# Feed-forward biases added by TensorE, small loads issued by SyncE, six buffers for the experts' inner rows

### Which function is being tuned?

```python
def bit_linear(x, w, b):          # gate, val (256 -> 1024) and out (1024 -> 256)
    scale_x = 127.0 / clip(max(abs(x), axis=-1), 1e-5)
    x_dq = clip(round(x * scale_x), -128, 127) / scale_x
    gamma_w = clip(mean(abs(w)), 1e-5)
    return x_dq @ (clip(round(w / gamma_w), -1, 1) * gamma_w).T + b

# 1: softmax(layernorm((p @ kv) @ kv.T / 16) * ln_gamma + ln_beta), kv = ctx @ W_k.T + b_k
x = x + tanh(g_xattn[0]) * L0_xattn(layernorm(x), ctx)
# 2: out(silu(gate(x)) * val(x)), each a bit_linear with a bias
x = x + tanh(g_ffn[0]) * L0_ffn(layernorm(x))
# 3: 16-head attention with rotary positions on the context
x = x + tanh(g_xattn[1]) * L1_xattn(layernorm(x), ctx)
# 4: mixture of 8 experts, top 2, capacity 320: relu(buf @ w1 + b1) @ w2 + b2
x = x + tanh(g_ffn[1]) * L1_ffn(layernorm(x))
```

### What does the change do?

Most of ScalarE's small loads go to SyncE's queue, behind x and the three weights. The gate and val biases come as one column array, which GpSimd divides by the weight scale and splits into bf16 parts; TensorE adds them in the feed-forward as a matmul of six rows per bank, scaled by parts of each row's scale, and no bias is broadcast. Silu reads PSUM, and one VectorE operation forms scaled val times gate. ScalarE normalises the first attention's scores, rounds the weights by adding a large constant, and duplicates the context rows; VectorE clamps the rounded weights. The key matmuls at the start move behind the first turned rows. In the experts the inner rows have six buffers for two, the last batch's route weights and scatter numbers come before the first split, the last expert's odd low halves are VectorE's, and GpSimd issues the seventh expert's adds between the eighth's low halves.

```diff
+NPART = 6
 TURN = (0, 2, 1, 3)
+NHR = 6
...
+        def low_done(eng, n):
+            m = n - (NE - 1) * MH
+            if m < 0:
+                eng.wait_ge(g_h, n + 1)
+            elif m % 2 == 0:
+                eng.wait_ge(g_h, (NE - 1) * MH + m // 2 + 1)
+            else:
+                eng.wait_ge(v_hl, m // 2 + 1)
...
+            sp.dma_start(gab, A["ln_gamma"].partition_broadcast(P)).then_inc(d_l, 16)
+            sp.dma_start(beb, A["ln_beta"].partition_broadcast(P)).then_inc(d_l, 16)
+            sp.dma_start(ctx_n[:, :, :], A["ctx"].rearrange("(t p) d -> p t d", p=P)).then_inc(d_r, 16)
+            sp.dma_start(kcos[:, :, :], A["kcos"]).then_inc(d_r, 16)
+            sp.dma_start(ksin[:, :, :], A["ksin"]).then_inc(d_r, 16)
+            sp.dma_start(ident16[:, :], A["ident16"]).then_inc(d_r, 16)
+            sp.dma_start(identb[:, :], A["identb"]).then_inc(d_r, 16)
+            sp.dma_start(gx[:, :], A["g_xattn"].partition_broadcast(P)).then_inc(d_g, 16)
+            sp.dma_start(gf[:, :], A["g_ffn"].partition_broadcast(P)).then_inc(d_g, 16)
...
-            for dst, name in ((gb_b, "gate_b"), (vb_b, "val_b"), (ob_b, "out_b")):
-                sp.dma_start(dst, A[name].partition_broadcast(P)).then_inc(d_gb, 16)
+            sp.dma_start(bcol[:, :], A["gvbT"]).then_inc(d_gb, 16)
+            sp.dma_start(ob_b, A["out_b"].partition_broadcast(P)).then_inc(d_gb, 16)
...
+            def bias_parts():
+                pool.wait_ge(v_thr, 1)
+                pool.wait_ge(d_gb, 32)
+                w = FH // P
+                for k in range(2):
+                    ins = nc.gpsimd.tensor_scalar(bcol[:, k * w:(k + 1) * w], bcol[:, k * w:(k + 1) * w], igw[:, k:k + 1], None,
+                                                  ALU.mult)
+                    link(ins)
+                link(nc.gpsimd.tensor_copy(bpart[:, :, 0], bcol[:, :]))
+                link(nc.gpsimd.tensor_tensor(brest[:, :], bcol[:, :], bpart[:, :, 0], ALU.subtract))
+                link(nc.gpsimd.tensor_copy(bpart[:, :, 1], brest[:, :]))
+                link(nc.gpsimd.tensor_tensor(bpart[:, :, 2], brest[:, :], bpart[:, :, 1], ALU.subtract))
+                link(nc.gpsimd.tensor_copy(bpart[:, :, 3:5], bpart[:, :, 0:2]))
+                nc.gpsimd.tensor_copy(bpart[:, :, 5], bpart[:, :, 0]).then_inc(g_bp, 1)
+            def row_parts(b):
+                pool.wait_ge(v_q, TPB * (b + 1))
+                ts = slice(TPB * b, TPB * b + TPB)
+                link(nc.gpsimd.tensor_copy(rpart[:, ts, 0:3], qs[:, ts].unsqueeze(2).broadcast_to([P, TPB, 3])))
+                link(nc.gpsimd.tensor_tensor(rrest[:, ts], qs[:, ts], rpart[:, ts, 0], ALU.subtract))
+                link(nc.gpsimd.tensor_copy(rpart[:, ts, 3:5], rrest[:, ts].unsqueeze(2).broadcast_to([P, TPB, 2])))
+                nc.gpsimd.tensor_tensor(rpart[:, ts, 5], rrest[:, ts], rpart[:, ts, 3], ALU.subtract).then_inc(g_rp, 1)
...
-            for b in range(1, B):
-                std(1, b)
-                if b == 2:
-                    add_out_bias(0)
-
-            def gate_value(t):
-                pool.wait_ge(a_silu, t + 1)
-                pool.wait_ge(v_gv, 2 * t + 2)
-                nc.gpsimd.tensor_tensor(v_sb[:, t % 2, UD:FH], v_sb[:, t % 2, UD:FH], g_sb[:, t % 2, UD:FH], ALU.mult)\
-                    .then_inc(g_u, 1)
-
-            for s in range(1, NT + 1):
-                gate_value(s - 1)
-                if s == 1:
-                    add_out_bias(1)
-                if s in (2, 4):
-                    add_out_bias(1 + s // 2)
-                if s >= 4 and s % 2 == 0:
-                    std(2, (s - 4) // 2)
+            bias_parts()
+            std(1, 1)
+            row_parts(0)
+            std(1, 2)
+            row_parts(1)
+            std(1, 3)
+            add_out_bias(0)
+            row_parts(2)
+            add_out_bias(1)
+            row_parts(3)
+            add_out_bias(2)
+            add_out_bias(3)
+            for b in range(B - 1):
+                std(2, b)
...
-            for e in range(NE):
+            def hidden_low(n):
+                pool.wait_ge(v_h, n + 1)
+                nc.gpsimd.tensor_tensor(hs[1][:, n % MH, :], hr[:, n % NHR, :], hs[0][:, n % MH, :], ALU.subtract).then_inc(g_h, 1)
+            for e in range(NE - 1):
                 for m in range(MH):
-                    n = e * MH + m
-                    pool.wait_ge(v_h, n + 1)
-                    nc.gpsimd.tensor_tensor(hs[1][:, m, :], hr[:, n % 2, :], hs[0][:, m, :], ALU.subtract)\
-                        .then_inc(g_h, 1)
+                    hidden_low(e * MH + m)
                 if e >= 1:
                     for i in range(3):
                         add_rows(e - 1, i)
             for i in range(3):
+                add_rows(NE - 2, i)
+                hidden_low((NE - 1) * MH + 2 * i)
+            hidden_low((NE - 1) * MH + 6)
...
-            act.dma_start(gx[:, :], A["g_xattn"].partition_broadcast(P)).then_inc(d_g, 16)
-            act.dma_start(gf[:, :], A["g_ffn"].partition_broadcast(P)).then_inc(d_g, 16)
...
+            act.dma_start(bkc[0:DC, :], A["b_k"].rearrange("(p a) -> p a", a=1)).then_inc(d_bk, 16)
+            act.dma_start(bkb, A["b_k"].partition_broadcast(P)).then_inc(d_bk, 16)
...
+            def gates_tanh():
+                act.wait_ge(d_g, 32)
+                A_(tgx[:, :], gx[:, :], ACT.Tanh).then_inc(s_tanh, 1)
+                A_(tgf[:, :], gf[:, :], ACT.Tanh).then_inc(s_tanh, 1)
+            def keys0():
+                act.wait_ge(d_bk, 32)
+                for i in range(2):
+                    act.wait_ge(p_kvT, i + 1)
+                    A_(kvT0[0:DC, 512 * i:512 * i + 512], bank[i][0:DC, :], ACT.Identity, bias=bkc[0:DC, :])\
+                        .then_inc(a_kvT, 1)
...
+            def sim_normed(b):
+                act.wait_ge(v_nb, b + 1)
+                sm = bank[SIM_BANK[b]].rearrange("p (a b) -> p a b", a=TPB)
+                for i in range(TPB):
+                    t = TPB * b + i
+                    ins = A_(y_sb[:, t, :], sm[:, i, :], ACT.Identity, bias=nb2[:, t:t + 1], scale=rstd2[:, t:t + 1])
+                ins.then_inc(a_z, 1)
+            def weight_rounded(i):
+                act.wait_ge(v_thr, 1)
+                act.wait_ge(a_abs, i + 1)
+                A_(wraw[i], wraw[i], ACT.Identity, bias=magic[:, :], scale=igw[:, i:i + 1]).then_inc(a_rw, 1)
...
                 if s < B:
                     rows_turned(s)
+                if s == 1:
+                    keys0()
                 if s >= 1:
                     out_turned(s - 1)
+                if s == 1:
+                    gates_tanh()
+                if s >= 2:
+                    sim_normed(s - 2)
                 if s in (1, 3):
                     weight_mean(s // 2)
             weight_mean(2)
-            act.wait_ge(v_kr, 2)
-            A_(kvr[0], kvdup[:, :, 0, :], ACT.Copy).then_inc(a_kr, 1)
+            sim_normed(B - 1)
+            act.wait_ge(v_ctx, 1)
+            for j in range(2):
+                A_(kvdup[:, :, j, :], ctx_n[:, :, :], ACT.Copy).then_inc(a_dup, 1)
+            A_(kvr[0], ctx_n[:, :, :], ACT.Copy).then_inc(a_kr, 1)
...
             sim_exp(0)
+            weight_rounded(0)
             for u in range(8):
                 unit_high(u)
                 if u >= 1:
                     unit_low(u - 1)
-                if u in (1, 3, 6):
-                    sim_exp({1: 1, 3: 2, 6: 3}[u])
+                if u in (1, 3, 5):
+                    sim_exp({1: 1, 3: 2, 5: 3}[u])
+                if u in (2, 4):
+                    weight_rounded(u // 2)
+                if u == 6:
+                    act.wait_ge(p_b6, 1)
+                    for k in range(2):
+                        A_(bias6[0:NPART, k * FH:(k + 1) * FH], bank[1 + 2 * k][0:NPART, :].bitcast(BF16), ACT.Copy)\
+                            .then_inc(a_b6, 1)
...
+                if s < NT:
+                    act.wait_ge(p_gate, s + 1)
+                    if s >= 2:
+                        act.wait_ge(v_gv, s - 1)
+                    A_(g_sb[:, s % 2, :], gate_ps, ACT.Silu, scale=sgs[:, s:s + 1]).then_inc(a_silu, 1)
+                if s + 2 < NT:
+                    q_turned(s + 2)
                 for u in units_at(s)[0:1]:
...
-                if s < NT:
-                    act.wait_ge(v_gv, 2 * s + 1)
-                    A_(g_sb[:, s % 2, :], g_sb[:, s % 2, :], ACT.Silu).then_inc(a_silu, 1)
+                if 1 <= s <= NT:
+                    t = s - 1
+                    act.wait_ge(v_qs2, t + 1)
+                    A_(v_sb[:, t % 2, :], v_sb[:, t % 2, :], ACT.Identity, bias=magic[:, :], scale=qs2[:, t:t + 1])\
+                        .then_inc(a_rnd, 1)
...
-            def below(i):
+                V.reciprocal(igw[:, :], gw[:, :]).then_inc(v_thr, 1)
+            def ternary(i):
+                dve.wait_ge(a_rw, i + 1)
                 dst = (gtern, vtern, otern)[i].rearrange("p a b -> p (a b)")
```

(205 more changed lines are left out.)

71 lines of the change are left out of this document (21 added, 50 removed).

### What does the profiler show before the change?

The page is one execution under the profiler, slowest core; times in us unless marked ns, Lnnn a source line. Parts: engine busy times, 40 slices in busy tenths (PEclk is TensorE's granted clock), DMA queues, the critical chain, the costliest instruction groups (busy, mean ns, idle before and its releaser), DMA issues.

```text
span 561.0 us, 11696 instructions
## 1 busy us (share of the span) xinstructions
PE 457.6 (82%) x4501; PEld 347.4 (62%) x4506; DVE 416.6 (74%) x953; ACT 263.4 (47%) x590; POOL 228.8 (41%) x236
## 2 busy tenths in 40 slices
PE   4486777576867999989897988988756999999991
PEld 2354544345745777777776877766643777777781
DVE  4079999998635888887998779786643778887860
ACT  0464336564324566655453545554412456666630
POOL 3048232322221232242255222441135288777775
PEclk9996578988878999999998999998787899999997
DMA  8990059000080000000024000100001367676613
GB/s 277 285 344 13 0 164 347 2 1 1 1 259 5 2 2 2 2 2 1 2 62 167 2 2 1 40 22 7 20 20 56 90 188 196 194 199 190 174 20 44
DMA packets 37864, 47.79 MB, mean 85 GB/s; under 512 B 7472, under 2 KB 32944, under 8 KB 37616
## 3 DMA queue, kind: packets, MB, share of 16 engines
q1 hardware_dynamic: 29728, 41.05, 22.6%
q0 software_dynamic: 4224, 4.79, 5.4%
q10 hardware_dynamic: 3856, 1.18, 0.9%
HBM read 41.18 MB, written 8.55 MB: 89 GB/s over the span
## 4 chain that ended last, share of the span: by engine, by line
PE 45%; DVE 32%; issue 8%; ACT 5%; ACTq 3%; POOL 3%; another core or an unknown queue 1%; DMA 1%; POOLq 0%; DVEq 0%
PE psum L1763 9%; PE psum L1508 6%; PE psum L1776 6%; PE psum L1599 3%; DVE lw L1025 3%; DVE lw L980 2%; PE psum L1559 2%; PE psum L1639 2%; PE psum L1566 2%; ACT lw L714 2%; DVE nmax L1067 2%; PE psum L1613 2%; DVE lw L1072 2%; DVE lw L1024 2%; DVE lw L1023 2%
## 5 line engine op out<-in xcount | busy, mean ns | idle before, releaser
L494 POOL TENSOR_TENSOR lw<-lw 128x512 f32<-128x512 f32 x48 | 60.7, 1269 | 155.7 <-DVE lw L1025 145.4
L1508 PE MATMUL psum<-lp 128*128 128x256 f16 x576 | 70.7, 278 | 4.5 <-DVE lw L1061 1.6
L714 ACT ACTIVATE lw<-psum,nmax 128x256 f32<-128x256 f32 x128 | 59.3, 469 | 27.6 <-DVE nmax L1067 27.6
L721 ACT ACTIVATE lw<-psum 128x512 f16<-128x512 f32 x64 | 38.3, 598 | 58.3 <-PE psum L1599 58.2
L1508 PEld LDWEIGHTS psum<-lp 128*128 128x128 f16 x576 | 55.2, 100 | 12.7 <-DVE lw L1061 1.8
L1763 PE MATMUL psum<-lw,se 128*128 128x320 f16 x384 | 57.4, 309 | 6.0 <-DVE lw L1284 4.8
L1072 DVE TENSOR_TENSOR lw<-psum,lw 128x512 f16<-128x512 f32 x64 | 43.6, 681 | 24.6 <-ACT lw L721 24.5
L555 POOL TENSOR_TENSOR lw<-lw 128x320 f16<-128x320 f32 x64 | 47.8, 749 | 26.8 <-DVE lw L1284 23.5
L1599 PE MATMUL psum<-identf,lw 128*128 128x128 f32 x256 | 42.3, 290 | 18.6 <-DVE lw L1072 13.2
L789 ACT ACTIVATE lw<-psum,b1w 128x320 f16<-128x320 f32 x64 | 33.7, 527 | 48.4 <-PE psum L1763 48.4
L1763 PEld LDWEIGHTS psum<-lw,se 128*128 128x128 f16 x384 | 37.6, 100 | 24.2 <-DVE lw L1284 5.5
(11 more groups left out here) (205 smaller groups left out, 987.0 us busy)
## 6 DMA issues: line engine op xcount, KB each, us to landing
se<-in_w SPq DMA_DIRECT2D x16, 1024.0 KB
dispatch<-in_empty SPq DMA_DIRECT2D x4, 662.5 KB, 10.6
lw<-dispatch SPq DMA_DIRECT2D x8, 265.0 KB
lp<-in_Wq SPq DMA_DIRECT2D x2, 1024.0 KB, 18.5
se<-in_WoT SPq DMA_DIRECT2D x1, 2048.0 KB, 13.2
lp<-in_w_kc_q SPq DMA_DIRECT2D x2, 768.0 KB, 15.7
x_sb<-in_x SPq DMA_DIRECT2D x2, 512.0 KB, 5.7
se<-in_gate_wT SPq DMA_DIRECT2D x1, 1024.0 KB, 9.2
```

Of the source, the lines that this page charges most:

```text
L494: nc.gpsimd.tensor_tensor(rope[:, c % QT, :], t1[:, c % 2, :], t2[:, c % 2, :], ALU.add)\
L714: A_(e_sb[:, n % 2, st * S:(st + 1) * S], bank[3 + n % 2][:, st * S:(st + 1) * S], ACT.Exp, bias=nmax[:, n % 2, st:st + 1], accum_out=esum ...
L1508: ins = M(tile_bank(c)[:, half * S:(half + 1) * S], m1[w][:, kc, half, col:col + P], (yth, ytl)[a][:, kc, b * S:(b + 1) * S], start=(n == ...
```

### How fast was the old version?

| | us |
|---|---|
| median of 3 runs | 564.42 |
| range of the runs | 563.31 to 566.25 |
| profiled execution, its own time | 562.89 |
| span of its profile | 561.0 |

### What did the forecast say?

VectorE was taken to set the pace over the first 138 us. Gains at the start, softmax stretch, loop, experts and end sum to 25 us, taking 564.4 to 539 us, range 528 to 551.

### What happened to the run time?

Run time went down by 2.8%.

The changed kernel takes 549.02 us (median of 4 runs, 547.78 to 549.70) against 564.11 us: the ratio is 0.9722, interval 0.9695 to 0.9749. That is 15.1 us less. The profiled execution took 549.25 us, its span is 547.4 us (561.0 before).

The account below looks back on a forecast made before the run.

Parts of the forecast that it names:

- Start: Kernel start: ScalarE keeps five load issues, first evictions about 10 us earlier, partly lost to the tanh's wait; 7 us gained.
- Softmax and rounding stretch: Before the feed-forward loop: VectorE sheds some 10 us, but ScalarE's added work and slow TensorE products leave about 5 us.
- Loop: Eight feed-forward tiles: VectorE about 2.2 us less, TensorE 1.1 us more per tile; 1.2 us a tile gained, 9 us.
- Experts and end: Experts: six inner buffers free VectorE and TensorE, 1 us; last expert's scatters issued as they come ready, 3 us.
- The strongest way to the other side: Feed-forward loop: TensorE stays at about half speed, 32 bias matmuls cost 17 us, time 570 us; slower given 0.04.

Follow-up runs that it names:

- the rounding put back: Changed kernel with ScalarE's rounding of the gated row put back behind the transposed row's copy and the second unit: 549.89 us, ratio 0.976.

### Why the prediction came out as it did

The forecast was 539 us with a range of 528 to 551 us; 549.0 us lies in the range, and faster was right. The gain was forecast as 25 us and is 15.1 us. The main cause of the measured gain is twofold: an earlier start, 6.1 us when it alone was changed, and 6.4 us less in the second attention, whose code is the same, because TensorE ran 10.2 us of it at half speed where it had run 23.9 us. The moved loop and softmax work, counted as the largest part (14 of 25 us), shortened neither of its stages. That the time still lies in the range is partly luck: the attention's 6.4 us were in no term, and without them, by an estimate from the two traces, it would have been some 555 us, outside.

- *Start: ScalarE is freed of its loads, 7 us.* Right within about a microsecond. ScalarE's first eviction came 7.8 us earlier (14.05 us for 21.86 us; 10 us were forecast), the first score statistics 6.6 us. With that start alone the old kernel took 557.84 us for 563.95 us; with the loads alone put back the changed kernel took 553.94 us for 549.02 us.
- *Softmax and rounding stretch: VectorE loses 10 us, half comes through, 5 us.* Nothing came through (57.05 us before, 57.12 us after, from the first statistics to the first peak). VectorE did fall from 14.48 to 11.49 of 15 us. But ScalarE's normalising and its copies of the context now stand ahead of TensorE's unit products, which began at 44.29 us, 9 us later than in the old kernel with the early start alone (35.21 us), and then set the pace in turn with their evictions at a low clock. Some 5.6 of these 9 us pass from the last scores to the first turned context row, in the statistics, normalising and copying; 2.8 us lie ahead of that, as TensorE needed 2.07 us for the scores of every batch, where it came to 1.13 us by the third with the early start alone. The step took half of VectorE's saving without asking when the next engine could begin.
- *Loop: 2.2 us less on VectorE, 1.1 us more on TensorE, 1.2 us a tile (the difference is 1.1 us), 9 us.* This is the step that failed most. "It nearly becomes the limit" understated it: the loop took 68.21 us where it had taken 66.64 us, 8.1 us a tile from peak to peak for 8.0. Both engines have slack by busy share (12.30 and 11.23 of 15 us), yet one turn takes 8.02 us, because TensorE's in-order work, a unit's evictions, the rounding and the copy on ScalarE and the out product follow one another. The four bias matmuls were priced at 0.27 us each and took 0.32 us, on that path: with these 32 matmuls left out, and the biases out of the sum, the kernel took 540.98 us, 8.0 us less. What VectorE saved, they gave back.
- *Experts and end: 1 us from six buffers, 3 us at the end.* The sum is about right in size, but only the end was read rightly. Routing and experts changed together added 3.3 us to the early start (557.84 to 554.55 us). Before against changed, forming the scatter numbers earlier gave 1.8 us, which no term had, and the experts 0.5 us: the last expert's end gained 2.7 us, and the stretch before it lost 2.2 us. The six buffers removed TensorE's wait of 4.80 us in the first inner product, but not the wait for GpSimd's low halves, which start behind the dispatch as before; by the end of the second inner product 1.5 of the 2.2 us were lost. In the kernel with the old loop and softmax the experts even took 1.8 us longer than with the early start alone (127.6 against 125.9 us).
- *Not in the sum at all: the attention behind the loop, 6.4 us.* Over eight kernels its length follows the time at half speed: 259.5 us with 23.9 us of it, 253.1 us with 10.2 us, 0.46 us for each us at half speed. The strongest way to the other side, a loop at half speed, did not happen: the clock was 1.00 from 75 to 150 us.

What stays open is why the clock behind the loop is granted so. The changed kernel and the one with only its loads put back had 10.2 us at half speed in the attention, the one with the rounding put back 17.1 us, those with the old loop and softmax or without the bias matmuls 20.5 to 23.9 us. But 32 redundant matmuls in the old loop did not lower that share (23.9 us; the kernel took 553.38 us), and the kernel with the old loop and softmax, but the new start, routing and experts (554.55 us), once took 549.75 us at a mean clock of 0.951, level with the changed one. The mean clock of a whole execution does not order the times either: the changed kernel's fastest execution, 547.78 us, had its lowest, 0.941. Nor do the attention's waits tell the two apart: at the same wait of 2.88 us for GpSimd the clock fell to half speed in the kernel before and stayed at full speed in the changed one. So the share of the moved loop and softmax work, 554.55 to 549.02 us, is associated with the clock and not explained; the intervals of the two ratios overlap slightly.

The Trainium skill's page "TensorE: Matmul & The Clock Gate", section "HAM oscillation — how this bites in real kernels", tells of a TensorE that falls back to its slow clock each time it has waited long for a transfer. The trace of the kernel before agrees in one place, though the wait was for an engine: TensorE waited 4.6 us for VectorE at 109.5 us and was at half speed from 109.9 to 113.3 us. By that rule the 32 redundant matmuls in the old loop should have kept the clock up, and inside the loop they did (13.2 us at half speed for 17.9 us), but the attention and the whole kernel gained nothing that can be told apart; so here it helps to read a stretch and not to forecast a total.

### What carries over to other kernels?

When work leaves a saturated engine, follow one turn of the loop through every in-order queue it enters: the sum of what follows one another is the new period, and slack by busy share does not shorten it. Price what is added on that turn at its full length, and check that moved work does not stand in front of another engine's next stage. Compare also the stages whose code is the same: there the granted clock can give or take as much as the change itself.

### What did the runs show of the hardware?

- At the start of the changed kernel the same four fp32 64x256 matmuls took 2.07 us in every batch to 37 us, and 1.13 us from the second batch on in the kernel before. The granted clock's column reads 1.00 there in both, but the profile's clock record begins only at 46.0 us in the one and at 31.4 us in the other, and the column reads 1.00 where there is no record. In the trace with the rounding put back the record covers them: 1.13 us at full speed (25.6 and 29.8 us), 2.07 us at half speed (33.9 us).
- GpSimd's first six low halves of the first expert took 0.74 to 0.76 us each; the last two, while VectorE split weights, 1.79 and 1.73 us. VectorE's first three splits there took 1.77 to 1.82 us, the fourth, with GpSimd done, 1.21 us. TensorE waited 1.26 and 1.19 us for these two low halves. The Trainium skill's page "SBUF — State Buffer", section "SBUF: two separate sides", says that a VectorE operation with two inputs in SBUF and a GpSimd one that reads it exclude each other on a shared pair of ports; the trace agrees, with both longer only while they overlap.
